# Moving attention's output projection from the patch loop to the expand stage

## The diff under test

The projection, its weights and the copy out of PSUM leave the attend stage. The normalised tile `rcp` (four heads of 32 rows: 24 features and 8 more) now has two buffers, and GpSimd gathers straight from it, on 128 rows instead of 96. `attended` is kept with 128 rows. Expand loads the 24 rows of each head with a transfer of its own (four in place of one), and projects each of the four tiles of a chunk into one PSUM bank, which VectorE then adds to x; VectorE's two loops over the tiles are interleaved.

```diff
@@ attend
-        av = sb("av", [C, 2, B * PS, W])
+        av = sb("av", [P, 2, B * PS, W])
-        rcp = sb("rcp", [P, T2])
-        pw = sb("pw", [C, T2])
+        rcp = sb("rcp", [P, 2, T2])
@@ attend, tensor
-                    if has(t - 3):
-                        after(pe, p_sb, 1, t - 3, 1)
...
                     s_unit(t, m, 7)
-                if has(t - 2):
-                    after(pe, o_n, 1, t - 2, 1)
-                    if has(t + 2):
-                        after(pe, v_sb, 1, t + 2, 1)
-                    else:
-                        after(pe, nmt_sb, 1, min(t, NP))
-                    nc.tensor.matmul(psM[0:C, :], wp[:], rcp[:], start=True, stop=True).then_inc(p_mm, 1)
                 if has(t - 1):
                     pv(t - 1, l, 0)
@@ attend, scalar
                     exp(t - 1, 1)
                     exp(t - 1, 2)
-                if has(t - 2):
-                    after(act, p_mm, 1, t - 2, 1)
-                    after(act, acc, 2, t - 2)
-                    nc.scalar.copy(pw[:], psM[0:C, :]).then_inc(p_sb, 1)
@@ attend, vector
                     after(dve, o_sb, 1, t - 2, 1)
-                    after(dve, p_mm, 1, t - 2)
+                    after(dve, acc, 2, t - 3)
-                    nc.vector.stream_shuffle(rcp[:], os_[:], [DV] * VW).then_inc(spread, 1)
+                    nc.vector.stream_shuffle(rcp[:, o % 2], os_[:], [DV] * VW).then_inc(spread, 1)
@@ attend, gpsimd: gather
-                after(pool, p_sb, 1, p, 1)
+                after(pool, o_n, 1, p, 1)
-                o3 = pw[:].rearrange("c (r w) -> c r w", w=PS)
+                o3 = one(rcp, p % 2).rearrange("c (r w) -> c r w", w=PS)
@@ expand, sync
-                    sp.dma_start(ain[:, m, :].rearrange("c (b n) -> c b n", b=B), a4[:, :, cols]).then_inc(loaded[m], 16)
+                    for h in range(HEADS):
+                        sp.dma_start(ain[h * DV:(h + 1) * DV, m, :].rearrange("c (b n) -> c b n", b=B),
+                                     a5[h, 0:DV, :, cols]).then_inc(loaded[m], 16)
@@ expand, tensor
+            def project(t, n, s):
+                if s == 0:
+                    pe.wait_ge(loaded[n], ARR * stack_count(t, n, U))
+                after(pe, summed, NT, t, s)
+                nc.tensor.matmul(pp[:], wp[:], ain[:, n, s * T:(s + 1) * T], start=True, stop=True).then_inc(projected, 1)
+
...
                 for b in range(B):
+                    if b == 0 and has(t + 1):
+                        project(t + 1, n, 0)
                     if has(t - 1):
                         hidden_a(t - 1, o, 2 * b)
                     if has(t + 1):
                         centre(t + 1, n, 2 * b)
+                        project(t + 1, n, 2 * b + 1)
...
                     if has(t):
                         share(t, b)
+                    if b == 0 and has(t + 1):
+                        project(t + 1, n, 2)
@@ expand, vector
-                    for s in range(NT):
+                for b in range(B):
+                    for s in (2 * b, 2 * b + 1):
+                        if not has(t + 1):
+                            continue
                         sl = slice(s * T, (s + 1) * T)
+                        after(dve, projected, NT, t + 1, s + 1)
                         nc.vector.scalar_tensor_tensor(
-                            out=tin[:, n, sl], in0=xin[:, n, sl], scalar=e.gain0[:, s // 2:s // 2 + 1], in1=ain[:, n, sl],
+                            out=tin[:, n, sl], in0=xin[:, n, sl], scalar=e.gain0[:, s // 2:s // 2 + 1], in1=pp[:],
                             op0=ALU.mult, op1=ALU.add).then_inc(summed, 1)
-                if has(t):
-                    for s in range(NT):
-                        after(dve, spread, 2, t, s // 2 + 1)
+                    for s in (2 * b, 2 * b + 1):
+                        if not has(t):
+                            continue
+                        if s == 2 * b:
+                            after(dve, spread, 2, t, b + 1)
@@ build
-    e.attn = dram("attended", (B, C, HW))
+    e.attn = dram("attended", (B, P, HW))
```

More of the change, by code:

```diff
@@ L406, in stage_attend @@
         wv = sb("wv", [C + 1, HEADS, VW])
-        wp = sb("wp", [P, C])
-        w_in = sb("w_in", [C, 2 * QK + C])
         n1w, n1b = sb("n1w", [C, 1]), sb("n1b", [C, 1])
-        half = sb("half", [C, 1])
+        half = sb("half", [P, 1])
         rest = sb("rest", [P, T2])
@@ L421, in stage_attend @@
         os_ = sb("os", [P, T2])
-        rcp = sb("rcp", [P, T2])
-        pw = sb("pw", [C, T2])
+        rcp = sb("rcp", [P, 2, T2])
+        w_in = rcp[0:C, 0, 0:2 * QK + C]
         psS = ctx.enter_context(nc.psum_tensor("at_psS", [P, 2, T], F32))
@@ L435, in stage_attend @@
         maxrow = [sem(f"maxrow{m}") for m in range(U)]
-        t_mm, t_exp, pv_mm, o_sb, spread, d_ln, d_rcp, o_n, p_mm, p_sb, acc, fin = (
-            sem(n) for n in ("t_mm", "t_exp", "pv_mm", "o_sb", "spread", "d_ln", "d_rcp", "o_n", "p_mm", "p_sb", "acc", "fin"))
+        t_mm, t_exp, pv_mm, o_sb, spread, d_ln, d_rcp, o_n, acc, fin = (
+            sem(n) for n in ("t_mm", "t_exp", "pv_mm", "o_sb", "spread", "d_ln", "d_rcp", "o_n", "acc", "fin"))
         a = e.aps
@@ L451, in _ @@
                 sp.dma_start(d, s).then_inc(w_loaded, 16)
-            sp.wait_ge(ready, 1)
-            for h in range(HEADS):
-                sp.dma_start(wp[h * VW:h * VW + DV, :], a["L0_conv_wproj"][h * DV:(h + 1) * DV, :]).then_inc(w_loaded, 16)
             def step(t, m, has):
@@ L475, in _ @@
             pe.wait_ge(w_done, 1)
-            nc.tensor.matmul(psM[C:C + 1, 0:2 * QK + C], n1b[:], w_in[:], start=True, stop=True).then_inc(w_bias, 1)
+            nc.tensor.matmul(psM[C:C + 1, 0:2 * QK + C], n1b[:], w_in, start=True, stop=True).then_inc(w_bias, 1)
             pe.wait_ge(w_done, 6)
@@ L584, in step @@
             def step(t, m, has):
-                n, l = (m + 2) % U, (m - 1) % U
+                n, l, o = (m + 2) % U, (m - 1) % U, (m - 2) % U
                 if has(t - 1):
@@ L602, in step @@
                     after(act, spread, 1, t - 2, 1)
-                    nc.scalar.activation(rcp[:], rcp[:], ACT.Ln).then_inc(d_ln, 1)
+                    nc.scalar.activation(rcp[:, o % 2], rcp[:, o % 2], ACT.Ln).then_inc(d_ln, 1)
                     after(act, d_ln, 1, t - 2, 1)
-                    nc.scalar.activation(rcp[:], rcp[:], ACT.Exp, scale=-1.0).then_inc(d_rcp, 1)
+                    nc.scalar.activation(rcp[:, o % 2], rcp[:, o % 2], ACT.Exp, scale=-1.0).then_inc(d_rcp, 1)
                 if has(t + 2):
@@ L627, in by_channel @@
                 return x.rearrange("c (d h) -> c h d", h=HEADS)
-            nc.vector.memset(wp[:], 0.0).then_inc(ready, 1)
             nc.vector.memset(ys[C:C + 1], 1.0).then_inc(ready, 1)
@@ L634, in _ @@
             nc.vector.tensor_copy(identb[:], e.ident[:]).then_inc(ready, 1)
-            dve.wait_ge(w_loaded, 16 * (5 + HEADS))
+            dve.wait_ge(w_loaded, 16 * 5)
             dve.nop().then_inc(w_done, 1)
-            dve.wait_ge(ready, 6)
+            dve.wait_ge(ready, 5)
             nc.vector.tensor_scalar(by_channel(wqk[0:C, 0:QK]), by_head(w_in[:, 0:QK]), n1w[:], DQ ** -0.5,
@@ L661, in step @@
             def step(t, m, has):
-                n = (m + 2) % U
+                n, o = (m + 2) % U, (m - 2) % U
                 if has(t - 1):
@@ L688, in step @@
                     after(dve, d_rcp, 1, t - 2, 1)
-                    nc.vector.tensor_tensor(rcp[:], os_[:], rcp[:], ALU.mult).then_inc(o_n, 1)
+                    nc.vector.tensor_tensor(rcp[:, o % 2], os_[:], rcp[:, o % 2], ALU.mult).then_inc(o_n, 1)
                 if has(t):
@@ L698, in step @@
                                                    op0=ALU.mult, op1=ALU.subtract).then_inc(nm2, 1)
-            pipeline(dve, NP, U, 2, 2, step)
+            pipeline(dve, NP, U, 2, 2, step, peel=4)
         @block.gpsimd
@@ L771, in halve @@
                 two = one(av, i % 2)[:, :, STEP * (first + 1):STEP * (last + 1)].rearrange("c r (k s) -> c r k s", s=STEP)[:, :, :, 0:2]
-                nc.gpsimd.tensor_tensor(two, two, half[:].unsqueeze(1).unsqueeze(1).to_broadcast([C, B * PS, last - first, 2]),
+                nc.gpsimd.tensor_tensor(two, two, half[:].unsqueeze(1).unsqueeze(1).to_broadcast([P, B * PS, last - first, 2]),
                                         ALU.mult).then_inc(fin, 1)
@@ L790, in finish @@
                     dup = mine[:, :, LAST:LAST + PS - 2]
-                    nc.gpsimd.tensor_tensor(dup, dup, half[:].unsqueeze(1).to_broadcast([C, B * PS, PS - 2]),
+                    nc.gpsimd.tensor_tensor(dup, dup, half[:].unsqueeze(1).to_broadcast([P, B * PS, PS - 2]),
                                             ALU.mult).then_inc(fin, 1)
@@ L810, in finish @@
                                 top = mine[:, b * PS + r:b * PS + r + 2, :]
-                                last = nc.gpsimd.tensor_tensor(top, top, half[:].unsqueeze(1).to_broadcast([C, 2, W]), ALU.mult)
```

(29 more changed lines are left out.)

## The computation

```python
attn = jax.nn.softmax(scores, axis=-1)
out = jnp.einsum('bhnm,bhmd->bhnd', attn, v)          # 4 heads of 24 features
out = out.transpose(0, 2, 1, 3).reshape(b * n, ps * ps, c)
tok = out @ wproj + tok
crop = tok.reshape(b, nh, nw, ps, ps, c).transpose(0, 5, 1, 2, 3, 4)
acc = jnp.zeros_like(x)
acc = acc.at[:, :, row_idx[:, None, :, None], col_idx[None, :, None, :]].add(crop)
x2 = acc * fh[None, None, :, None] * fw[None, None, None, :]   # overlaps are averaged
tok2 = x2.transpose(0, 2, 3, 1).reshape(b, h * w, c)
y = _layernorm(tok2, norm2_w, norm2_b)
y = _gelu(y @ fc1_w + fc1_b)                          # 96 -> 192
```

## The kernel as it stood

| what | value |
|---|---|
| profiled execution: its time / its span | 9169.65 us / 9168.1 us |
| TensorE (PE) busy | 8075.9 us, 88% |
| VectorE (DVE) busy | 6033.7 us, 66% |
| ScalarE (ACT) busy | 5138.5 us, 56% |
| GpSimd (POOL) busy | 2024.1 us, 22% |
| attend, 2000 to 2100 us: PE / DVE / ACT / POOL busy, DMA share | 93.02 / 77.78 / 73.26 / 47.58 us, 0.34 |
| expand, 4450 to 4550 us: PE / DVE / ACT / POOL busy, DMA share | 90.85 / 46.02 / 70.41 / 31.66 us, 0.96 |

### Profiler output for the unedited kernel

How to read it: one execution, slowest core, us unless ns; L and a number is a source line. 1 busy time by engine, 2 the same in 40 slices (tenths; PEclk the granted TensorE clock), 3 DMA queues, 4 the chain that set the end, 5 groups by cost and what they waited for, 6 DMA issues and landing times. The chain is left out here.

```text
span 9168.1 us, 166345 instructions
## 1 busy us (share of the span) xinstructions
PE 8075.9 (88%) x47413; PEld 4024.7 (44%) x47413; DVE 6033.7 (66%) x11949; ACT 5138.5 (56%) x8164; POOL 2024.1 (22%) x2821
## 2 busy tenths in 40 slices
PE   2988999999999999996989989988778999989998
PEld 0324555555555555553222245542224555545554
DVE  6346777777777777775444456664446777767776
ACT  2985777777777777774767622222213444444444
POOL 0003444444444444443323212220000000000000
PEclk9998999999999999998999989998888999989999
DMA  7663343333333333332899989999992122021220
GB/s 272 200 188 102 107 123 115 107 106 119 120 108 107 115 121 110 108 107 75 267 282 284 279 252 311 313 295 290 283 274 64 41 55 55 14 69 27 55 55 28
DMA packets 1122399, 1376.85 MB, mean 150 GB/s; under 512 B 122338, under 2 KB 930338, under 8 KB 1103522
## 3 DMA queue, kind: packets, MB, share of 16 engines
q1 hardware_dynamic: 855136, 1149.85, 42.0%
q0 software_dynamic: 30672, 110.12, 4.5%
q10 hardware_dynamic: 236530, 116.22, 4.2%
HBM read 605.63 MB, written 483.26 MB: 119 GB/s over the span
## 5 line engine op out<-in xcount | busy, mean ns | idle before, releaser
L658 DVE TENSOR_REDUCE at_mx<-at_psS 128x2 f32<-128x512 f32 x2888 | 1890.8, 686 | 107.7 <-PE at_psS L483 37.1
L581 ACT ACTIVATE at_pr<-at_psT 128x1024 f32<-128x1024 f32 x1444 | 1440.1, 1025 | 458.3 <-PE at_psT L493 458.3
L483 PE MATMUL at_psS<-at_ks,at_qs 96*128 96x256 bf16 x5776 | 1001.4, 275 | 47.8 <-DVE at_mx L658 3.2
L493 PE MATMUL at_psT<-at_qs,at_ks 98*128 98x256 bf16 x5776 | 874.4, 273 | 34.7 <-DMA at_qs<-at_nmt 34.0
L1203 PE MATMUL cv_ps<-cv_hin,cv_band 128*128 128x390 f32 x2304 | 772.8, 495 | 76.8 <-POOL cv_band L1191 70.2
L505 PE MATMUL at_psO<-at_pr,at_vs 128*32 128x256 f32 x11552 | 774.7, 386 | 2.1 <-ACT at_pr L581 2.1
L1241 DVE TENSOR_TENSOR cv_z<-cv_d,cv_hin 64x1152 f32<-64x1152 f32 x384 | 551.0, 1435 | 288.7 <-ACT cv_d L1220 282.7
L483 PEld LDWEIGHTS at_psS<-at_ks,at_qs 96*128 96x128 bf16 x5776 | 480.9, 98 | 554.0 <-DVE at_mx L658 431.5
L1326 PE MATMUL ct_ps<-ct_zin,ct_w 96*96 96x512 f32 x1024 | 557.6, 707 | 165.9 <-DVE ct_out L1355 137.5
L493 PEld LDWEIGHTS at_psT<-at_qs,at_ks 98*128 98x128 bf16 x5776 | 529.6, 97 | 255.2 <-issue 193.6
L1203 PEld LDWEIGHTS cv_ps<-cv_hin,cv_band 128*128 128x128 f32 x2304 | 431.0, 190 | 419.6 <-issue 56.2
(11 more groups left out here) (215 smaller groups left out, 13899.2 us busy)
## 6 DMA issues: line engine op xcount, KB each, us to landing
at_qs<-at_parts SPq DMA_DIRECT2D x2166, 64.0 KB, 2.5
at_ks<-at_parts SPq DMA_DIRECT2D x2166, 64.0 KB, 2.5
cv_hin<-hidden SPq DMA_DIRECT2D x192, 594.0 KB, 5.4
hidden_sum<-cv_z ACTq DMA_DIRECT2D x192, 576.0 KB, 6.8
ct_zin<-hidden_sum SPq DMA_DIRECT2D x126, 768.0 KB, 15.1
hidden<-ex_hida SPq DMA_DIRECT2D x72, 1056.0 KB, 5.6
at_ys<-y_normed POOLq DMA_DIRECT2D x152, 384.0 KB, 5.4
stats_xin<-x SPq DMA_DIRECT2D x24, 2048.0 KB, 7.1
```

What stands on the lines that cost most here:

```text
L483: mm = nc.tensor.matmul(psS[:, u % 2, (h % 2) * TOK:(h % 2 + 1) * TOK], qs[0:KQ, m, h, b * TOK + nt * P:b * TOK + nt * P + P], ks[0:KQ, m, ...
L493: mm = nc.tensor.matmul(psT[:, u % 2, h % 2, kt * TOK:(kt + 1) * TOK], ks[0:KM, m, h, b * TOK + kt * P:b * TOK + kt * P + P], qs[0:KM, m, ...
L581: nc.scalar.activation(pr[:, u].rearrange("p h k n -> p h (k n)"), psT[:, u % 2, :, :], ACT.Exp).then_inc(t_exp, 1)
L658: nc.vector.tensor_reduce(mx[:, 2 * hp:2 * hp + 2, b * 2 + nt], psS[:, u % 2, :].rearrange("p (h k) -> p h k", h=2), AX.X, ALU.max).then_i ...
```

## Measured

The kernel now needs 3.7% more time.

The kernel takes 9540.94 us after the change (median of four runs, 9518.29 to 9550.34) against 9187.48 us before: slower by a ratio of 1.0373, with a 95% interval of 1.0350 to 1.0397. The forecast was 9285 us, so the direction holds and the time lies outside the range.

The account below looks back on a forecast made before the run. TensorE, the busiest engine in both stages (93% of an attend window, 91% of an expand window), was taken as the bound. 9183 - 152 (attend) + 256 (expand) = 9287 us; forecast 9285 us, range 9150 to 9380 us.

Parts of the forecast that it names:

- GpSimd isn't on the path: Attend: the ScalarE copy that also goes comes behind the exponentials, and GpSimd's work does not set TensorE's pace; no size given.
- The gain in attend, 152 us: Attend: taking the projection out of 361 patch steps saves 0.42 us a patch, 152 us in all.
- the 563 us of projection and wait: Attend: projection busy 397.9 us plus TensorE's 165.2 us wait ahead of it, 1.56 us a patch; not all comes back.
- about 1 us had been foreseen: Attend: without the projection, TensorE would wait a microsecond for ScalarE's exponential before the attention output.
- the term, 0.42 us a patch: Attend: the attention output would start at about 2003.2 instead of 2003.62, leaving 0.42 us a patch.
- The cost in expand, 256 us: Expand: each of 64 chunks grows by about 4.0 us from the added projections, 256 us.
- the 0.58 us that a window of before showed: Expand: a same-size matmul instruction is busy 31.4/54 = 0.58 us; eight more add 4.65 us a chunk.
- less 0.7 us of wait: Expand: TensorE's wait for VectorE and the transfer behind it, 0.7 us a chunk, is set against the added matmuls.
- should hide: Expand: added rows and smaller transfers should cost no time once TensorE alone sets the pace.
- a net of 104 us: Whole kernel: expand's 256 us cost less attend's 152 us gain, taking 9183 to 9287 us.
- the way to the other side: Attend: ScalarE's chain moves ahead too, giving back 563 us; kernel 8876 us. Faster by over 0.5% had chance 0.15.

## Afterwards

### Why the direction was right and the size wrong

**The main cause.** The kernel took 9541 us instead of 9187 mostly because, in attend, GpSimd's strip load (384 KB) and store (512 KB) came to be issued right ahead of, or together with, ScalarE's 8 KB transfer of the row maxima, which TensorE waits for. With nothing changed but the place of those two issues, the kernel took 9263.67 us instead of 9540.94, 277 us less. The same move made in the kernel before gained 45 us, so 232 of the 353 us are what the change added by this collision, and the other 121 us are what it costs without it. TensorE's waits for the maxima were 250 us, against 34 before. The long ones left it at a granted clock of 0.50, its 1.2 GHz level: after one of 2.80 us it stayed there for 6 us. The mean clock in attend went from 1.00 to 0.95, and the matmuls that stayed took about 194 us longer. The Trainium skill, "TensorE: Matmul & The Clock Gate", section "HAM oscillation — how this bites in real kernels", tells of the same pattern, in which waits for transfers between bursts of matmuls bring the clock down, with waits of some 3 to 5 us. The pattern agrees with this trace; the length doesn't, as waits of 2.5 to 2.8 us were followed by the low clock here too (15 of 17), and the measurement decides.

**The step that failed: "GpSimd isn't on the path".** By it, attend was to gain 152 us; it lost 188. GpSimd's arithmetic isn't on the path. But its gather no longer waits for the projection and ScalarE's copy, it starts earlier against the maxima, and what GpSimd issues next are large transfers. In one step before, the maxima were issued at 1007.70 us, the store at 1007.84 and the load at 1008.97; in one after, store and load went out at 2009.05 and 2010.27, ahead of the maxima at 2010.30. The rows to read were the transfer issues, by order of time, and the question was who moves when the two instructions ahead of the gather go. The larger store was no part of it: with 96 of the 128 rows stored the kernel still took 9531.76 us. The load did most of the harm: with it alone moved the kernel took 9329.49 us, and the 79 steps in which it went out at most 0.5 us ahead of the maxima or 0.3 us behind hold 196.6 of the 249.8 us of waiting. The Trainium skill, "DMA: Bandwidth & Descriptors", section "Issuing engines are not separate DMA queues", says that transfers started by ScalarE and GpSimd run on the same DMA engines and interleave; the runs agree with that, as transfers from one held up the other's.

**The gain in attend, 152 us, would have been 51 us without the collision.** With the transfers moved in both kernels, attend took 3445.9 us against 3497.3. (Against the kernel before as it was, 3525.4, it is 79.5 us or 0.22 us a patch, but that takes in what the move itself gained.) The reasoning held in part: not all of the 563 us of projection and wait can come back, since ScalarE's exponentials stand behind it. TensorE's new wait for them was 336 us in all, 0.93 us a patch, where about 1 us had been foreseen. But the term, 0.42 us a patch, was read from one place in the step. In the steps of the table below, the attention output starts 0.36 us earlier against the first exponential, and over a third of that is given back before the next one. One of the eight loads of each strip, still only 1.0 to 1.4 us ahead of the maxima, takes another part (the 43 us of waiting that were left, and a clock of 0.98).

| from the timelines of a steady step, us | before | after, transfers moved |
|---|---|---|
| first exponential (1999.61; 2001.18) to attention output (2003.62; 2004.83) | 4.01 | 3.65 |
| from there to the next first exponential (2009.21; 2010.56) | 5.59 | 5.73 |
| the step | 9.60 | 9.38 |

**The cost in expand, 256 us, came out at 179 us, by errors that partly cancel.** The first: eight matmul instructions a chunk were taken at the 0.58 us that a window of before showed, less 0.7 us of wait. The window was not the stage: over all of expand the wait ahead of centring was 82.4 us, or 1.3 us a chunk. And the clock and the other matmuls were held fixed. With the centring matmuls of the kernel before made twice, the same number and shape as the projection adds, expand grew by 110 us, because TensorE's idle time fell by 57.6 us and its clock rose from 0.92 to 0.98, which made all the old matmuls shorter too. The second: the split transfers "should hide". They, or the loops of VectorE that were interleaved with them, do not quite: with the projection left out and both kept, expand took 1008.6 us, 77 us more than before. How much of that is left with the projection in, and which of the two makes it, stays open. These are single runs, and two traces of the same expand differed by 19 us.

**The net without the collision was close by luck.** With load and store moved in both kernels, the change costs 121 us (9263.67 against 9142.97); the forecast had a net of 104 us. But both of its terms were about 100 us too large: attend gave 51 us and not 152, expand cost 162 us and not 256. Neither was right in size, and the two misses cancel. That the kernel got slower rests on sound ground, since expand's cost is above attend's gain in the runs too. The full return of 563 us, the way to the other side, did not happen: ScalarE's exponential sets the start of the attention output, in 341 recorded waits of 1.06 us on average in the kernel with the transfers moved.

### What to carry to other kernels

When a change takes links out of a chain, list what the engine at its end does next. If it issues transfers, put their issue times beside those of the small transfers that a busy engine waits for, before and after: a few hundred KB issued at nearly the same moment as 8 KB cost more here (232 us) than the move of the projection itself (121 us). Issue bulk transfers right after a small one that matters has been issued, or well before it (with the load 2 us or more ahead, 108 steps had no wait above 0.77 us), and look at the issues outside the loop as well. And price added work on an engine whose clock moves by a run with that work doubled, since its busy time alone said 272 us where 110 us were paid.

### What the runs showed of the hardware that was not expected

- An 8 KB transfer issued 0.03 us after a load of 384 KB and 1.25 us after a store of 512 KB was used 5.8 us after its issue, and 3.7 us after when the two came behind it. A load issued just behind it held it up too: after the change, in 38 steps with the load less than 0.3 us behind and the store some 1.1 us ahead, the median wait was 2.7 us.
- With the change made, none of 53 waits for the maxima under 1.5 us was followed by slow matmuls (meaning that one of the next four groups of four transposed-score matmuls took about 1.0 us and not 0.6); of 34 waits of 1.5 to 2.5 us, 19 were, and of 43 waits above that, 40. After the wait of 2.80 us, the granted clock was 0.50, and the eight value matmuls that followed took 1.91 us and not 1.06.
- More work made TensorE faster: expand with its centring doubled ran at a granted clock of 0.98, and at 0.92 without.
